# Beginning of a six-layer decoder kernel rewritten: first head from the second batch's norm on, input's low parts by VectorE from PSUM, thin and context products among dense ones

**Profiler page.** One profiled execution on the slowest core, in us unless ns is written; L12 is line 12 of the kernel. 1 busy time (PEld: TensorE's weight loads), 2 busy tenths in 40 slices (PEclk: granted clock), 3 DMA queues, 4 the chain that ended last, 5 costly groups with the idle time before them and its releaser, 6 DMA issues.

```text
span 944.2 us, 16780 instructions
## 1 busy us (share of the span) xinstructions
PE 896.1 (95%) x5636; PEld 751.4 (80%) x5636; DVE 616.3 (65%) x1626; ACT 481.8 (51%) x1582; POOL 362.5 (38%) x301
## 2 busy tenths in 40 slices
PE   5899999999999999999899997899999999989998
PEld 3899999999999888787566665667777767779997
DVE  6677767777775365543366777676676662488887
ACT  3466556565654012243687783366666564533332
POOL 3523333333331010002265585576776664720000
PEclk9989999999999999899999999899999999999999
DMA  5301101101002300600000000000020110000000
GB/s 128 140 31 32 59 33 36 56 31 61 31 31 97 112 1 26 265 34 1 1 1 2 1 2 0 1 1 1 2 90 1 45 46 1 1 1 13 12 11 11
DMA packets 12278, 34.12 MB, mean 36 GB/s; under 512 B 2680, under 2 KB 7800, under 8 KB 11200
## 3 DMA queue, kind: packets, MB, share of 16 engines
q1 hardware_dynamic: 12224, 33.42, 10.2%
HBM read 32.36 MB, written 1.05 MB: 35 GB/s over the span
## 4 chain that ended last, share of the span: by engine, by line
PE 81%; DVE 10%; ACT 4%; POOL 3%; issue 1%; DMA 0%; DVEq 0%; ACTq 0%; POOLq 0%
PE bank L1827 13%; PE bank L2342 7%; PE bank L2246 7%; PE bank L1940 6%; PE bank L1841 5%; PE bank L2281 4%; PE bank L2422 3%; PE bank L1877 3%; PE bank L1865 3%; PE bank L2305 3%; PE bank L2316 3%; PE bank L2326 3%; PE bank L2294 3%; PE bank L1852 3%; POOL work L739 2%; PE bank L2067 2%
## 5 line engine op out<-in xcount | busy, mean ns | idle before, releaser
L691 POOL TENSOR_TENSOR norm<-norm,half 128x8 f32<-128x8 f32 x32 | 52.4, 1637 | 145.3 <-DVE norm L901 145.3
L1827 PE MATMUL bank<-W_hi,H_hi 128*128 128x384 f32 x256 | 94.7, 370 | 3.5 <-DVE work L952 2.7
L777 POOL TENSOR_TENSOR work<-work,l_rc 128x512 f32<-128x512 f32 x64 | 65.3, 1042 | 63.5 <-DVE l_rc L1236 63.5
L1827 PE MATMUL bank<-W_hi,H_lo 128*128 128x384 f32 x256 | 87.9, 344 | 0.0
L1827 PE MATMUL bank<-W_lo,H_hi 128*128 128x384 f32 x256 | 87.9, 343 | 0.0
L1687 ACT ACTIVATE work<-bank,l_nm 128x256 f32<-128x256 f32 x128 | 58.9, 472 | 48.7 <-DVE l_nm L1230 48.3
L739 POOL TENSOR_TENSOR work<-work,a_rc 128x512 f32<-128x512 f32 x64 | 65.3, 1041 | 47.0 <-DVE a_rc L1169 46.7
L1230 DVE TENSOR_REDUCE l_nm<-bank 128x2 f32<-128x512 f32 x64 | 41.2, 686 | 46.0 <-PE bank L2294 46.0
L663 POOL TENSOR_TENSOR ln_r<-ln_var,half 128x2 f32<-128x2 f32 x24 | 16.7, 698 | 128.5 <-DVE ln_var L851 128.5
L1450 ACT COPY work<-bank 128x512 f32<-128x512 f32 x64 | 37.5, 586 | 55.4 <-PE bank L1852 55.4
L1643 ACT ACTIVATE work<-bank,a_nm 128x256 f32<-128x256 f32 x128 | 60.0, 502 | 6.9 <-DVE a_nm L1165 6.6
(11 more groups left out here) (260 smaller groups left out, 2667.8 us busy)
## 6 DMA issues: line engine op xcount, KB each, us to landing
HN<-in_w_head SPq DMA_DIRECT2D x15, 512.0 KB, 3.2
work<-in_qkv_b SPq DMA_DIRECT2D x16, 192.0 KB, 3.4
o_w<-in_o_w SPq DMA_DIRECT2D x1, 2048.0 KB, 8.5
big<-in_wq SPq DMA_DIRECT2D x1, 2048.0 KB, 12.2
o_w<-in_wo_T SPq DMA_DIRECT2D x1, 2048.0 KB, 17.0
big<-in_e_gu SPq DMA_DIRECT2D x1, 2048.0 KB, 7.2
work<-in_wkc SPq DMA_DIRECT2D x1, 1536.0 KB, 6.4
big<-in_qr_T SPq DMA_DIRECT2D x1, 1536.0 KB, 6.7
```

What stands on the lines that cost most here:

```text
L691: nc.gpsimd.tensor_tensor(norm[:, 1, a, :], norm[:, 0, a, :], half[:, 0:NT], ALU.pow).then_inc(ss_pow, 1)
L777: nc.gpsimd.tensor_tensor(l_p[:, n], l_p[:, n], l_rc[:, n, :].unsqueeze(2).broadcast_to([P, TB, S]), ALU.mult).then_inc(lp_ok, 1)
L1827: ins = mm(PJ[t % 3][:, 0:3 * D0], x_part[:, k, cols], w_part[:, j, k, 0:3 * D0], start=(k == 0 and m == 0), stop=(k == KT - 1 and m == 2))
```

**Starting point.**

| what | value |
|---|---|
| time, median of 3 runs (lowest to highest) | 947.36 us (943.49 to 948.45) |
| profiled execution, its time and its span | 946.04 us, 944.2 us |
| TensorE, VectorE, ScalarE, GpSimd busy over the span | 95%, 65%, 51%, 38% |
| TensorE busy from 0 to 10, 10 to 20, 20 to 30 and 30 to 40 us | 1.09, 8.61, 8.01 and 8.11 us |
| granted clock from 30 to 40, 40 to 50, 50 to 60 and 60 to 70 us | 0.83, 0.81, 0.85 and 1.00 |
| share of TensorE in the chain that ended last | 81% |
| one input batch's turn (four transposes) at 21.18 us | 1.09 us |

**Computes.**

```python
x = x + _L0_attn_ref(_layernorm(x), q_w, q_b, k_w, k_b, v_w, v_b, a_w, a_b, b_w, b_b, og_w, o_w, o_b)  # 16 heads of 128: projections, beta from b_w, gate from og_w
x = x + _L0_xattn_ref(_layernorm(x), ctx_512, W_k, b_k, ln_gamma, ln_beta)   # keys and values are ctx_512 (64 wide) times W_k
x = x + _L0_ffn_ref(_layernorm(x), U, V, W1, b1, W2, b2)
x = x + _L1_attn_ref(_layernorm(x), Wqkv_w, Wqkv_b, out_w, out_b)
x = x + _L1_xattn_ref(_layernorm(x), ctx_512, Wq, w_kc_q, w_kc_kv, W_qr, W_kr, Wo)  # ctx_512 with rotary positions: the "latents"
x = x + _L1_ffn_ref(_layernorm(x), w_gate, w_gate_up, w_down, w_sh_gate_up, w_sh_down)
```

**Modification.** The first head's weights are loaded behind the second batch of x, and the second head's early, into the still empty place of the output weights, whose own load moves behind the heads. VectorE normalizes batches 0 to 2, ScalarE rounds the high parts of the input straight from PSUM, and VectorE, in place of GpSimd, subtracts the low parts from PSUM. TensorE starts head 0 after two turns; the turns of batches 2 and 3, the beta products (in four parts) and the first gate stand between head 0's tiles. The context's keys and values move into head 1. The latents' rotation on VectorE and their turn move behind the last head. The bias on x, one GpSimd operation over all tiles before, is added tile by tile within the loop over heads. The buffer places that go with this are left out below.

```diff
@@ -270,27 +270,27 @@
         gate = work[:, 6 * T:8 * T].rearrange("p (j t) -> p j t", j=2)
         qkv_b = work[:, 8 * T + 256:9 * T].rearrange("p (j c) -> p j c", j=2)
         w_new = HN[:, NT // 2:NT, :].rearrange("p t d -> p (t d)")
-        w_first = o_w[:, 0:KT * 4 * D0 // D, :].rearrange("p h d -> p (h d)")
+        w_first, w_second = [o_w[:, 4 * n:4 * n + 4, :].rearrange("p h d -> p (h d)") for n in range(2)]
         sq_out = sb("sq_out", [P, 2, D0])
         PJ = bank[0:3]
         TQ = bank[3][:, :].rearrange("p (n t) -> p n t", n=2)
         SC = [b[:, :].rearrange("p (t i) -> p t i", t=4) for b in bank[4:6]]
         OV = [b[:, :].rearrange("p (t d) -> p t d", t=4) for b in bank[6:8]]
...
@@ -596,27 +599,28 @@
                 sp.dma_start(X[:, TB * b:TB * b + TB, :], xv[:, TB * b:TB * b + TB, :]).then_inc(ld_x[b], 16)
                 if b == 0:
                     sp.dma_start(ident[:, :], a["ident"]).then_inc(ld_c, 16)
-            sp.dma_start(w_first, a["w_head"][0]).then_inc(ld_w, 16)
-            for dst, src in ((ctxT, "ctxT"), (wk_T[:, :], "wk_T"), (bk_col[:, :], "bk"), (ctx_tok, "ctx"),
-                             (cos_k, "cos_k"), (sin_k, "sin_k")):
+                if b == 1:
+                    sp.dma_start(w_first, a["w_head"][0]).then_inc(ld_first[0], 16)
+            sp.dma_start(qkv_b[:, 0], a["qkv_b"][0].partition_broadcast(P)).then_inc(ld_b[0], 16)
+            sp.dma_start(b_w[:], a["b_w"]).then_inc(ld_bt, 16)
+            sp.dma_start(bb_row[:, :], a["bb"].partition_broadcast(P)).then_inc(ld_bt, 16)
+            sp.dma_start(w_second, a["w_head"][1]).then_inc(ld_first[1], 16)
+            for dst, src in ((ctxT, "ctxT"), (wk_T[:, :], "wk_T"), (bk_col[:, :], "bk")):
                 sp.dma_start(dst, a[src]).then_inc(ld_cx, 16)
             sp.dma_start(bk_row[:, :], a["bk"].rearrange("c o -> (c o)").partition_broadcast(P)).then_inc(ld_cx, 16)
-            for dst, src in ((b_w, "b_w"), (mask, "mask")):
-                sp.dma_start(dst[:], a[src]).then_inc(ld_1, 16)
-            for dst, src in ((bb_row, "bb"), (ob_row, "ob")):
-                sp.dma_start(dst[:, :], a[src].partition_broadcast(P)).then_inc(ld_1, 16)
-            for j in range(2):
-                sp.dma_start(qkv_b[:, j], a["qkv_b"][j].partition_broadcast(P)).then_inc(ld_b[j], 16)
-            sp.wait_ge(ln_tr, B)
-            sp.dma_start(w_new, a["w_head"][1]).then_inc(ld_w, 16)
-            sp.wait_ge(w_lo, 1)
-            sp.dma_start(o_w[:], a["o_w"]).then_inc(ld_o, 16)
+            sp.dma_start(mask[:, :], a["mask"]).then_inc(ld_1, 16)
+            sp.dma_start(qkv_b[:, 1], a["qkv_b"][1].partition_broadcast(P)).then_inc(ld_b[1], 16)
+            sp.dma_start(ob_row[:, :], a["ob"].partition_broadcast(P)).then_inc(ld_1, 16)
             with nc.sync.Fori(1, H0 // 2) as i:
                 for j in range(2):
                     sp.wait_ge(w_lo, 2 * i + j)
                     sp.dma_start(w_new, a["w_head"][2 * i + j]).then_inc(ld_w, 16)
                     sp.wait_ge(pj_read, 2 * NT * i - NT + NT * j)
                     sp.dma_start(qkv_b[:, j], a["qkv_b"][2 * i + j].partition_broadcast(P)).then_inc(ld_b[j], 16)
+            sp.dma_start(o_w[:], a["o_w"]).then_inc(ld_o, 16)
+            sp.wait_ge(w_lo, H0)
+            for dst, src in ((ctx_tok, "ctx"), (cos_k, "cos_k"), (sin_k, "sin_k")):
+                sp.dma_start(dst, a[src]).then_inc(ld_k, 16)
             sp.wait_ge(pj_mm, NT * H0)
             for dst, src in ((gam_row, "gam"), (bet_row, "bet")):
                 sp.dma_start(dst[:, :], a[src].partition_broadcast(P)).then_inc(ld_2, 16)
@@ -669,21 +673,16 @@
                 nc.gpsimd.tensor_tensor(W_lo[:, j].rearrange("p k c -> p (k c)"), src,
                                         W_hi[:, j].bitcast(F32).rearrange("p k c -> p (k c)"), ALU.subtract).then_inc(w_lo, 1)
 
-            for b in range(B):
-                ln_power(0, b)
-                if b == 2:
-                    weights_lo(0, 0, w_first)
-
-            for b in range(B):
-                pool.wait_ge(h_hi, b + 1)
-                nc.gpsimd.tensor_tensor(H_lo[:, :, b * S:b * S + S], HT[:, :, b * S:b * S + S],
-                                        H_hi[:, :, b * S:b * S + S].bitcast(F32), ALU.subtract).then_inc(h_lo, 1)
-
-
-            pool.wait_ge(ln_h, B)
-            pool.wait_ge(ld_1, 16 * 4)
-            nc.gpsimd.tensor_tensor(X[:, :, :], X[:, :, :], ob_row[:, :].unsqueeze(1).broadcast_to([P, NT, D]),
-                                    ALU.add).then_inc(x_bias, 1)
+            ln_power(0, 0)
+            ln_power(0, 1)
+            weights_lo(0, 0, w_first)
+            ln_power(0, 2)
+            ln_power(0, 3)
+
+            def add_bias(t):
+
+                return nc.gpsimd.tensor_tensor(X[:, ds(t, 1), :].rearrange("p o d -> p (o d)"),
+                                               X[:, ds(t, 1), :].rearrange("p o d -> p (o d)"), ob_row[:, :], ALU.add)
 
             def norm_power(h, a):
 
@@ -692,13 +691,17 @@
 
             norm_power(0, 0)
             pool.wait_ge(qs_ok, 1)
-            weights_lo(1, 1, w_new)
+            weights_lo(1, 1, w_second)
+            pool.wait_ge(ln_h, B)
+            pool.wait_ge(ld_1, 16 * 2)
             with nc.gpsimd.Fori(0, H0 // 2 - 1) as i:
                 for j in range(2):
                     norm_power(2 * i + j, 1)
                     norm_power(2 * i + j + 1, 0)
                     pool.wait_ge(qs_ok, 4 * i + 2 * j + 3)
                     weights_lo(2 * i + j + 2, j, w_new)
+                add_bias(i)
+            add_bias(NT - 1).then_inc(x_bias, 1)
             norm_power(H0 - 2, 1)
             norm_power(H0 - 1, 0)
             norm_power(H0 - 1, 1)
@@ -872,28 +875,27 @@
                 ln_stats(s, b, place)
                 ln_apply(s, b, place)
 
-            for b in range(B):
+            def input_stats(b):
+
                 v.wait_ge(ld_x[b], 16)
-                ln_rows(0, b)
-
-
-            v.wait_ge(ld_cx, 16 * 7)
-            v.wait_ge(kvn_mm, 1)
-            nc.vector.tensor_tensor(kv[:, :, :], bank[3][:, :].rearrange("p (t c) -> p t c", t=NT),
-                                    bk_row[:, :].unsqueeze(1).broadcast_to([P, NT, XC]), ALU.add).then_inc(kvn_ok, 1)
-            hf = XC // 2
-            for b in range(B):
-                two = slice(TB * b, TB * b + TB)
-                nc.vector.tensor_tensor(rot_k[:, two, 0:hf], ctx_tok[:, two, hf:XC], sin_k[:, :, 0:hf], ALU.mult)
-                nc.vector.tensor_tensor(rot_k[:, two, hf:XC], ctx_tok[:, two, 0:hf], sin_k[:, :, hf:XC], ALU.mult)
-                ins = nc.vector.tensor_tensor(lat[:, two, :], ctx_tok[:, two, :], cos_k, ALU.mult)
-            link(ins)
-            link(nc.vector.tensor_tensor(lat[:, :, :], lat[:, :, :], rot_k, ALU.add))
-            for j in range(2):
-                ins = nc.vector.tensor_copy(lat2[:, :, j * XC:j * XC + XC], lat[:, :, :])
-            ins.then_inc(lat_ok, 1)
-            v.wait_ge(ld_1, 16 * 4)
-
+                ln_stats(0, b)
+
+            def input_lo(b):
+
+                v.wait_ge(h_hi, b + 1)
+                cols = slice(b * S, b * S + S)
+                nc.vector.tensor_tensor(H_lo[:, :, cols], bank[6 + b % 2][:, :].rearrange("p (k t) -> p k t", k=KT),
+                                        H_hi[:, :, cols].bitcast(F32), ALU.subtract).then_inc(h_lo, 1)
+
+            input_stats(0)
+            input_stats(1)
+            ln_apply(0, 0)
+            ln_apply(0, 1)
+            input_stats(2)
+            input_lo(0)
+            input_lo(1)
+            input_stats(3)
+            ln_apply(0, 2)
 
             def norms_of(g, j, a):
 
@@ -956,18 +958,27 @@
 
                 for t in range(NT):
                     take_tile(h, j, t, after, pairs)
+                    if not after and t == 1:
+                        input_lo(2)
+                        ln_apply(0, 3)
+                    if not after and t == 4:
+                        input_lo(3)
                     if after and t == 1:
                         scale_of(h - 1, 1 - j, 1)
                         weigh_keys(h - 1, 1 - j)
                         take_gate(h, j, 0)
                     if t == 3:
                         norms_of(h, j, 0)
-                        if not after:
-                            take_gate(h, j, 0)
                     if t == 4:
                         if after:
                             take_gate(h, j, 1)
                         scale_of(h, j, 0)
+                        if after == 1:
+                            v.wait_ge(kvn_mm, 1)
+                            nc.vector.tensor_tensor(kv[:, :, :], bank[5][:, :].rearrange("p (t c) -> p t c", t=NT),
+                                                    bk_row[:, :].unsqueeze(1).broadcast_to([P, NT, XC]), ALU.add).then_inc(kvn_ok, 1)
+                    if not after and t == 5:
+                        take_gate(h, j, 0)
                     if after and t == 5:
```

(177 more changed lines are left out.)

**Effect.** The edit saved 1.3% of the run time.

The kernel takes 933.80 us after (median of 4 runs, 932.50 to 934.82) and 946.60 us before (median of 4 runs, 943.49 to 948.45): a ratio of 0.9867, 95% interval 0.9837 to 0.9897. The profiled executions have spans of 930.5 and 944.2 us.

The account below looks back on a forecast made before the run. TensorE, hardly waiting from 60 to 345 us, was taken as the bound. Terms: 11 + 2.7 - 9.5 + 3 + 3 - 2, about 8 us gained, up to 14; predicted 937 us, range 930 to 943.

Parts of the forecast that it names:

- span of 8 to 14: Whole kernel: gain of about 8 us, up to 14 if thin products hide entirely in loads and the clock holds.
- what the beginning gains reaches the end: TensorE, 60 to 345 us: it waits only 0.2 us in all, so a gain in the beginning should reach the end.
- The start, put at 12 us: Head 0's first projection: starts after two norms in place of four, at 12 us instead of 23.09; 11 us gained.
- the first weights set the start: Ahead of head 0: weights' load lands near 7.5 us instead of 9.9, then cast (1.05) and low part (2.34) follow.
- The 2.71 us wait in head 0: TensorE's wait while GpSimd formed low parts and the bias: goes, 2.7 us gained.
- The 9.5 us given back: Heads 0 and 1: context products (two times 3.67 us) and two turns (1.1 each) remain TensorE work, 7.3 + 2.2.
- cheaper thin products: Moved thin products on TensorE: shorter at full clock, 3 us more gained.
- The clock, put at 3 us: 30 to 60 us: clock about 5 us short of 1.00; some 3 us back without the lone beta block and wait.
- The costs, 2 us: New in-order handovers in head 0 cost 1 us, the latents' rotation behind the last head another 1.
- New waits within head 0: Head 0: new in-order handovers should cost 1 us.

**Why the prediction was right, and where its steps were off.**

The kernel took 946.6 us before and 933.8 us after. The forecast was 937 us, between 930 and 943: the direction and the size were right, the gain being 12.8 us where some 10 was forecast. The sum of the forecast gave only 8 us; it chose 10 out of a span of 8 to 14. The premise that what the beginning gains reaches the end was right: TensorE hardly waits there (0.4 us from 60 to 345 us), and the lead of 12.4 us that it has at head 2 is there to 0.01 us at the end of the 14 heads of the loop. Within the beginning the terms were off: the start brought 1 us less, and the moved products, the clock and the latents' turn together some 4 us more. The chosen 10 lies nearer than the sum without a term that says why, and 1 to 2 us came from the clock late in the execution, of which the forecast said nothing; that much is luck.

**The main cause, by putting the parts back one at a time.** TensorE comes to its dense products earlier, and the products that stood ahead of them or between heads 0 and 1 went to places that cost less. Three parts carry the gain. With the context's products put back ahead of the first head the work behind the heads is 5.4 us later; with the latents' rotation and turn (and the beta products as one block) put back around the first head, 4.9; with all four turns of the input put back ahead of the first head, 2.8. Taken against the first turn of each execution, which the loads shift by up to 1.6 us, that is 5.6, 4.1 and 2.5, together 12.3 us. The whole change gains 11.5 us at that point, 12.6 in this measure, which leaves out that the change itself makes the first turn 1.1 us later. Three parts carry nothing that the traces show: the beta products in one block without the latents (0.6 us earlier than after in this measure), the bias on x as one operation (0.3 earlier), and low parts by GpSimd (0.4 earlier). The times of whole runs are coarser: by their ratios the three parts cost 5.8, 2.2 and 2.7 us, the three others 2.4 (with the 942.35 us of one run in it), 0.2 and 0.1, each uncertain by some 2 us or more. They bear out that the context's products are the largest part, and cannot tell the latents' or the turns' part from that of the beta block.

**The start, put at 12 us: 13.11, and not for the reason given.** The step "the first weights set the start" failed. Their low part is ready at 10.75 us (8.40 + 2.35), as forecast. What ends last is VectorE: its norm of the second batch takes 2.65 us beside GpSimd's subtraction over the weights, 0.74 before, which holds the second turn back to 11.28, and the low parts come at 12.28, behind the statistics of the third batch. The Trainium skill (GPSIMD Engine Reference, Specifications) says that GpSimd's SBUF interfaces are shared with VectorE, with contention for two-port modes or two SBUF inputs; the trace agrees that the two contend, 2.65 us against 0.74, and no run shows which of the two conditions the norm meets. Ahead of that, the first norm now stands behind the second batch's statistics and so behind its load, for which VectorE waits 0.8 us after, and 1.5 and 2.45 us in two of the kernels with a part put back: this too the forecast left out. The earlier load of the weights was not undone by itself, so its worth stays open.

**The earlier start is not worth its microseconds.** With all four turns ahead of the first head it starts 5.6 us later, at 18.70, but the work behind the heads is only 2.8 us later. The two turns within head 0 cost 0.71 and 0.43 us. Its first four tiles take 6.77 us (7.48 less the turn) where they take 5.12 behind four turns, since products come 0.32 us apart (TensorE at the lower of its two clock levels) for 5.8 us in the one case, up to 18.90, and for 1.7 us in the other.

**The 2.71 us wait in head 0: gone, as forecast, but none of the suspected parts makes it alone.** It was tied to GpSimd's low parts and bias. Either alone, put back in the new order, adds at most a wait of 0.6 us; so does the latents' rotation (0.2 us). Before, the latents' two copies stood ahead of head 0's tiles on VectorE, and the second took 4.75 us beside the bias's 4.71; with the latents back and the bias in the loop both copies together take 0.76. That the pair made the wait is read from these times; the pair was not put back together.

```profile
26.31 4.71 POOL L685 TENSOR_TENSOR X<-X,ob_row 128x2048 f32<-128x2048 f32 x1
26.55 4.75 DVE L893 COPY work<-lat 128x512 f32<-128x512 f32 x1
```

**The 9.5 us given back (context 7.3, turns 2.2): too much.** The keys cost 1.00 us twice and the values 1.92 at full rate, the turns 0.71 (still at the lower rate) and 0.43: 5.1 us. The forecast had this as a separate 3 us of cheaper thin products, so its net of 6.5 was 1.4 us too high.

**What the forecast did not see: the context's products stand where TensorE would wait.** In head 1 VectorE and ScalarE are busy with the chain of beta (exponential, logarithm, table loads). With the context's products put back ahead of head 0, TensorE waits 1.46 and 2.13 us there and 16 products behind the wait take 3.00 us in place of 1.95, so heads 0 and 1 shed under 1 us of the 3.9 us of work that was taken out of them. The products within head 1 thus cost almost nothing.

**The clock, put at 3 us from the beta block and the wait: 4.7 us, and the block alone did not cost it.** Before, TensorE falls to its lower level twice, and products of 384 columns then last 0.52 us in place of 0.34:

```profile
33.10 0.52 PE L1827 MATMUL bank<-W_hi,H_lo 128*128 128x384 f32 x1
...
48.55 0.52 PE L1827 MATMUL bank<-W_hi,H_lo 128*128 128x384 f32 x1
```

The first time is behind the 2.71 us wait: the next six products of 384 and six of 512 columns take 4.09 us (from 31.89), and such twelve take 2.53 after (from 23.80). The second time is behind the latents' eight transposes and the 32 beta products, from within that block to the start of head 1: the block takes 4.23 us, and 3.50 at full rate; the next twelve products of 384 and six of 512 take 5.98 (from 47.77), and 3.56 in head 2 after (from 55.02). In sum that is 4.7 us. The granted clock is 0.83, 0.81 and 0.85 from 30 to 60 us before, and 1.00 after. With the beta products alone put back as one block it stays 1.00 and head 1 at full rate; with the latents' eight transposes ahead of that block it falls to 0.81 and 0.85, and the start of head 1, up to the second context product's end, takes 9.0 us where it takes 5.9. The wait was not put back by itself, so its share (1.6 us) is read from the order of the rows. The Trainium skill (TensorE: Matmul & The Clock Gate, What's actually happening) has the clock gate at half rate by default and released by activity, 1.2 and 2.4 GHz; the trace agrees, with 384 columns in 0.32 and 0.175 us.

**The costs, 2 us: too much.** The latents' turn behind the heads costs 0.87 us (12.37 us of lead ahead of it, 11.50 behind), and their rotation on VectorE (3 us) fits in before TensorE's next product. The forecast charged this and left out that the same eight transposes no longer stand ahead of head 1, where they took 0.88 us. New waits within head 0 were put at 1 us: there are none. Head 1 has two, of 0.4 and 0.8 us, the first in place of 0.5 us before.

Added up as measured (10.0 at the start, 2.7 of wait, 4.7 of clock and 0.9 of transposes gained; 5.1 of products, 0.9 behind the heads and 0.7 of waits given back), the terms make 11.6 us, and 11.5 is what the trace shows at the first turn behind the heads.

**What to carry to other kernels.**

Where one engine works without a wait, look in its stretch for the place in which its partners run a serial chain of their own, and put independent work there: 3.9 us of products cost under 1 us in such a place, and the same products took 7.2 us ahead of the first dense product. Short products in a row are less harmful than the block they grow into: 32 beta products alone kept the full clock, with eight transposes ahead of them they did not. An earlier start is worth less than its microseconds where work moves behind it and the clock is still at its lower level: 5.6 us of start brought 2.8, the rest being 1.1 us of turns and 1.7 us of slower products.

**What the runs showed of the hardware that was not expected.**

VectorE's stall beside GpSimd depends on the operation: the norm of a batch (two operations, SBUF to SBUF) grew from 0.74 to 2.65 us beside the weights' low part, and to 3.67 us where GpSimd went on to the input's low part, while operations on PSUM with the bias of a head kept their 0.42 us beside a GpSimd subtraction of 1.29 us.

The granted clock of a row can be 1.00 where products are still at the lower level: after the change it reads 1.00 from 10 to 20 us, and the products of 384 columns are 0.32 us apart (1.2 GHz) up to 18.90 us. The distance of equal products tells the level there. So a granted clock of 1.00 is not 2.4 GHz throughout in the first 20 us, as the sentence under the table of the profile before has it.
